# A second weight buffer filled ahead of its place in a soft mixture-of-experts kernel

## The edit

The w2 of the ninth pair gets a buffer too, behind that of its w1. SyncE issues this load once xs_full says that the last couple's slots are in PSUM, and leaves it out where group 2's w2 is loaded. VectorE copies it to slot 0 of the ring behind group 0's w2 stage. The small tiles that shared this space are laid out anew: wide, logit and y_sb1 lie over the two buffers, since they are written later, and the others behind them. The tile late grows from 6520 to 7488 columns.

```diff
-LATE = 6520
+LATE = 7488
...
+        (logit, wide, y_sb1), end = carve(late, 0, [B * NE, B * S, D])
+        assert end <= W1C + W2C, end
+        (h_sb, h_t, act_t, y_sb0, batch_of_row, b2_rows, expert_rows, max_c, den_c, rec_c), end = carve(
+            late, W1C + W2C, [F, F, F, D, B, D, P, B, B, B])
...
+        ahead_w1 = late[:, 0:W1C].rearrange("p (k f) -> p k f", k=KT1)
+        ahead_w2 = late[:, W1C:W1C + W2C].rearrange("p (e t d) -> p e t d", e=2, t=KT2)
...
-            sp.dma_start(ahead, w1_pairs[SLOTS]).then_inc(ahead_loaded, 16)
+            sp.dma_start(ahead_w1, w1_pairs[SLOTS]).then_inc(ahead_w1_loaded, 16)
             sp.wait_ge(yt_full, J * NC)
             load_w2(7, 7)
+
+            sp.wait_ge(xs_full, NC)
+            sp.dma_start(ahead_w2, w2_pairs[SLOTS]).then_inc(ahead_w2_loaded, 16)
...
                     for slot in own:
                         sp.wait_ge(w1_loaded[slot], 16 * (i + 1))
+                        if g == 2 and slot == 0:
+                            continue
                         load_w2(slot, i * SLOTS + slot)
...
                 dve.copy_predicated(y_sb[u], odd.to_broadcast([P, D]), psum[:, 4, D:2 * D]).then_inc(y_ready, 1)
+                if g == 0:
+                    dve.wait_ge(ahead_w2_loaded, 16)
+                    dve.tensor_copy(w2_slot(0), ahead_w2).then_inc(w2_loaded[0][0], 16)
                 if g + 1 < NG:
                     choose_experts(g + 1)
```

More of the change, by code:

```diff
@@ L65, in carve @@
             return views, at
-        (logit, wide, h_sb, h_t, act_t, y_sb0, y_sb1, batch_of_row, b2_rows, expert_rows), end = carve(
-            late, 0, [B * NE, B * S, F, F, F, D, D, B, D, P])
-        moe_end = end
+        (logit, wide, y_sb1), end = carve(late, 0, [B * NE, B * S, D])
+        assert end <= W1C + W2C, end
+        (h_sb, h_t, act_t, y_sb0, batch_of_row, b2_rows, expert_rows, max_c, den_c, rec_c), end = carve(
+            late, W1C + W2C, [F, F, F, D, B, D, P, B, B, B])
+        assert end <= LATE, end
         logit = logit.rearrange("p (b n) -> p b n", b=B)
@@ L81, in tower_kernel @@
         b2_rows = b2_rows[0:NE, :]
-        ahead = late[:, 0:W1C].rearrange("p (k f) -> p k f", k=KT1)
+        ahead_w1 = late[:, 0:W1C].rearrange("p (k f) -> p k f", k=KT1)
+        ahead_w2 = late[:, W1C:W1C + W2C].rearrange("p (e t d) -> p e t d", e=2, t=KT2)
         def w1_slot(k):
@@ L105, in tower_kernel @@
             late, W1C, [J * D, J * D, J * D, 3 * S, J * D, 3 * S, S, S, P, J * P, P, 2 * 2 * DB])
-        (stats, mv, var, rs, tmp, eps, neg_half, small, par, den_y, rec_y, max_c, den_c, rec_c, phi_w), end = carve(
-            late, max(end, moe_end), [36, 12, 8, 8, 8, 6, 8, 16, 2, J * H, J * H, B, B, B, 6])
+        (stats, mv, var, rs, tmp, eps, neg_half, small, par, den_y, rec_y, phi_w), end = carve(
+            late, end, [36, 12, 8, 8, 8, 6, 8, 16, 2, J * H, J * H, 6])
         assert end <= LATE, end
@@ L155, in tower_kernel @@
         b2_loaded = sem("b2_loaded")
-        ahead_loaded = sem("ahead_loaded")
+        ahead_w1_loaded = sem("ahead_w1_loaded")
+        ahead_w2_loaded = sem("ahead_w2_loaded")
         zeroed = sem("zeroed")
@@ L1001, in _ @@
                 if g == 0:
-                    dve.wait_ge(ahead_loaded, 16)
-                    dve.tensor_copy(w1_slot(0), ahead).then_inc(w1_loaded[0], 16)
+                    dve.wait_ge(ahead_w1_loaded, 16)
+                    dve.tensor_copy(w1_slot(0), ahead_w1).then_inc(w1_loaded[0], 16)
                 for part, (t0, t1) in enumerate(((0, 4), (4, KT2))):
```

## The computation

```python
xn = _l2norm(x, axis=2)
logits = jnp.einsum('bmd,dnp->bmnp', xn, phin)
d = jax.nn.softmax(logits, axis=1)
c = jax.nn.softmax(logits.reshape(b_, m_, n_ * p_), axis=-1).reshape(b_, m_, n_, p_)
xs = jnp.einsum('bmd,bmnp->bnpd', xn, d)
h = jax.nn.gelu(jnp.einsum('bnpd,ndh->bnph', xs, w1) + b1[None, :, None, :], approximate=False)
ys = jnp.einsum('bnph,nhd->bnpd', h, w2) + b2[None, :, None, :]
y = jnp.einsum('bnpd,bmnp->bmd', ys, c)
```

## Baseline

| what | before |
|---|---|
| time, median of 3 runs | 318.94 us (318.79 to 320.09) |
| the profiled execution's own time | 319.5 us |
| its span | 317.8 us |
| TensorE (PE) busy | 256.3 us, 81% |
| VectorE (DVE) busy | 189.5 us, 60% |
| ScalarE (ACT) busy | 101.2 us, 32% |
| moved by DMA | 82.05 MB, mean 258 GB/s |
| chain that ended last, by engine | PE 36%, DMA 33%, DVE 12%, ACT 8% |
| mean granted TensorE clock | 0.930 |

### Profiler output for the unedited kernel

One profiled execution on the slowest core, in us unless ns is written; L12 is line 12 of the kernel. 1 busy time (PEld: TensorE's weight loads), 2 busy tenths in 40 slices (PEclk: granted clock), 3 DMA queues, 4 the chain that ended last, 5 costly groups with the idle time before them and its releaser, 6 DMA issues.

```text
span 317.8 us, 5906 instructions
## 1 busy us (share of the span) xinstructions
PE 256.3 (81%) x2381; PEld 177.7 (56%) x2381; DVE 189.5 (60%) x505; ACT 101.2 (32%) x225; POOL 67.8 (21%) x70
## 2 busy tenths in 40 slices
PE   2956697899999889987487993998989692898886
PEld 2944474667767576755333543875656370286435
DVE  6789666686878668384203365767747280185435
ACT  0200446467585856672314235002020110110110
POOL 5730878688443211011000000000000000000000
PEclk9995779999999999999659999899999999699979
DMA  4963175837591000009807999999999999999926
GB/s 77 269 231 121 12 231 143 314 53 297 152 423 48 2 0 2 3 5 385 354 7 281 415 413 426 411 419 425 406 421 417 410 423 416 412 423 408 384 89 200
DMA packets 21852, 82.05 MB, mean 258 GB/s; under 512 B 2592, under 2 KB 8192, under 8 KB 17728
## 3 DMA queue, kind: packets, MB, share of 16 engines
q1 hardware_dynamic: 17360, 77.78, 61.9%
q0 software_dynamic: 1920, 2.36, 3.6%
q10 hardware_dynamic: 2544, 1.53, 1.8%
HBM read 79.89 MB, written 1.77 MB: 257 GB/s over the span
## 4 chain that ended last, share of the span: by engine, by line
PE 36%; DMA 33%; DVE 12%; ACT 8%; issue 6%; POOL 2%; SPq 1%; POOLq 0%; DVEq 0%; ACTq 0%
PE psum L403 33%; DMA ring<-in_L_ffn_w_dram 31%; PE psum L249 3%; ACT ring L1088 3%; ACT ring L1074 2%; DVE late L727 2%; POOL late L380 2%; DMA late<-in_L_tok_tok_table_dram,late 2%; DVE ring L722 1%; ACT late L1097 1%; DVE late L796 1%; ACT ring L1076 1%; DVE late L911 1%; ACT combine_t L1107 1%; DVE late L999 1%
## 5 line engine op out<-in xcount | busy, mean ns | idle before, releaser
L403 PE MATMUL psum<-late 128*128 128x192 f32 (+3 forms) x432 | 81.8, 340 | 8.2 <-DVE late L970 4.0
L403 PEld LDWEIGHTS psum<-late 128*128 128x128 f32 (+1 forms) x432 | 71.1, 203 | 15.8 <-issue 7.3
L403 PE MATMUL psum<-ring 128*32 128x128 f32 (+5 forms) x912 | 67.5, 334 | 12.2 <-ACT ring L1088 5.4
L403 PEld LDWEIGHTS psum<-ring 128*32 128x32 f32 (+3 forms) x912 | 46.2, 154 | 29.8 <-issue 19.8
L403 PE MATMUL psum<-ring,late 128*32 128x384 f32 (+2 forms) x432 | 45.4, 489 | 1.8 <-ACT late L1175 1.8
L403 PE MATMUL psum<-ring,slots_t 128*32 128x384 f32 x384 | 37.5, 544 | 9.3 <-DMA ring<-in_L_ffn_w_dram 7.9
L988 DVE TENSOR_TENSOR hidden<-hidden,psum 128x384 f32<-128x384 f32 x64 | 35.5, 554 | 9.5 <-PE psum L403 4.4
L722 DVE SCALAR_TENSOR_TENSOR ring<-ring,late 128x512 f32<-128x512 f32 x48 | 31.4, 695 | 11.3 <-ACT ring L1088 10.1
L403 PEld LDWEIGHTS psum<-ring,late 128*32 128x32 f32 (+1 forms) x432 | 21.5, 125 | 21.0 <-issue 21.0
L403 PEld LDWEIGHTS psum<-ring,slots_t 128*32 128x32 f32 x384 | 14.2, 121 | 30.6 <-issue 28.9
L249 PE MATMUL psum<-ident,late 128*128 128x128 f32 x112 | 19.1, 288 | 14.9 <-DVE late L999 5.4
(11 more groups left out here) (109 smaller groups left out, 221.6 us busy)
## 6 DMA issues: line engine op xcount, KB each, us to landing
ring<-in_L_ffn_w_dram SPq DMA_DIRECT2D x59, 1152.0 KB, 11.3
ring<-in_L_ffn_w_dram SPq DMA_DIRECT2D x8, 576.0 KB, 6.2
out_dram<-hidden SPq DMA_DIRECT2D x8, 192.0 KB, 2.1
late<-in_L_ffn_w_dram SPq DMA_DIRECT2D x1, 1152.0 KB, 13.4
late<-in_L_tok_tok_table_dram,late POOLq DMA_INDIRECT x16, 3.4
ring<-in_L_tok_type_table_dram SPq DMA_DIRECT2D x1, 192.0 KB, 3.6
ring<-in_L_attn_Wq_dram ACTq DMA_DIRECT2D x2, 96.0 KB
ring<-in_L_attn_Wk_dram ACTq DMA_DIRECT2D x2, 96.0 KB
```

The source lines that it names most:

```text
L403: return pe.matmul(to, of, by, start=start, stop=stop, skip_group_check=True)
```

## On the chip

Faster: a run takes 0.68% less time than it did.

The changed kernel took 317.53 us (median of 20 runs, 314.80 to 318.92) against 319.23 us (median of 20, 317.91 to 321.64) for the kernel before beside it. The ratio is 0.9932, with an interval of 0.9912 to 0.9951, so the change makes the kernel faster by 0.5 to 0.9%. Its profiled execution took 316.07 us, with a span of 314.3 us where it was 317.8 us.

What follows compares the result with a forecast made beforehand. The prediction took the stream of expert weights, with DMA full at 416 GB/s, to bound the kernel once the expert phase runs. 318.94 - 2.84 = 316.1 us; it predicted 316.0 us, range 314.6 to 317.1 us.

Steps and rivals of the forecast that it cites:

- The main step: Expert phase: the full DMA stream sets the pace; moving one 1152 KB load into the 162 to 165 us hole shortens it.
- The size: Full stream, passed on whole at the seventh group's w1 matmuls: 1.18 MB at 416 GB/s, 2.84 us less.
- possible extra gain: Seventh group's w1 stage, 6.54 us against 4.08 us for a like w2 stage: shorter idle time before it may soften that.
- The price: VectorE copy behind the first group's select, like one of 1.40 us, fits 3.03 us idle; load starts some 15 us ahead.
- Nothing of the work after 270.5 us is changed: From the seventh group's w1 matmuls at 270.51 us to the end, the chain runs through TensorE with its work unchanged.
- The rival: TensorE slows in two more stages, 2.46 us each, ending at about 321 us; slower by over 0.5% given 0.04.

## Afterwards

### Why the prediction was right, and how far

**The main step held.** The prediction said that the stream of expert weights sets the pace from 168 us on, and that one load of 1152 KB put into a time when DMA stood still shortens it by 2.84 us (1.18 MB at 416 GB/s). The main cause of the outcome is just this one load. With that load left out of the kernel before, and no other change to its work, the ratio was 0.9919 (0.9891 to 0.9946); the change itself had 0.9932 (0.9912 to 0.9951) in one sitting and 0.9904 (0.9872 to 0.9936) in another. With everything that the change adds (new layout, early load, copy) but the load still in its old place too, there was no gain: 1.0033.

**The size was right behind 168 us.** Counted in the traces from the first load of the full stream to the last combine, the kernels with all loads took 141.34 to 141.36 us and those with one less 138.12 to 138.48 us. That is 3.03 us on the mean, against 2.84 us forecast. Nearly all of it has two parts:

- The seventh group's w1 stage, which waits for the stream, starts 2.60 us earlier on the mean of four traces (102.48 less 99.89 us). This is a little under 2.84 us, and in some of the four traces a part of the stream went slower: in the first trace of the changed kernel the eight loads issued from 199.57 us on took 23.40 us, and in the kernel before those from 203.10 us on took 22.56 us.
- That w1 stage itself is shorter: a mean of 6.61 us with all loads, 6.27 us with one less. The prediction named this as a possible extra gain, from the shorter idle time before the stage. The gain is 0.35 us, but the reason wasn't borne out: with one load less, 4.92 us of idle time left the stage at 6.54 us, as in the kernel before, and 5.79 us of it brought 5.96 us; with two loads less, 3.83 us of it came with 6.94 us. What goes with the stage's length is how long before its start TensorE's clock had fallen to half: by an estimate from the granted clock in windows of 1 us (0.85 from 268 to 269 us in the kernel before; 0.92 and 0.74 from 264 to 265 us in the changed kernel and with two loads less) 1.8 us before the stage of 6.54 us, 3.0 us before that of 5.96 us and 1.0 us before that of 6.94 us. The prediction had no such step, so that the gain came this time is luck.

**The price was right.** The prediction said that VectorE's copy fits into idle time and that the load ahead lands early enough. The copy took 1.35 us and left 1.77 us of VectorE's 3.03 us of idle time. With the load left out and neither early load nor copy, the kernel took 316.39 us, no better than the changed kernel's 315.93 us beside it.

**Right only in part: "Nothing of the work after 270.5 us is changed".** In the profile after, the last group's w2 stage runs at full clock and waits 1.27 us for the last half load in its middle; before, it ran at half clock from about 303 to 306 us and no wait was seen. With that wait it took 5.55 us, instead of 5.77 us. Only with a second load left out were both gone, and the stage took 4.11 us.

**The median lies 0.4 us above the range.** 317.53 us is outside 314.6 to 317.1 us, while the kernel before had 319.23 us in the same runs, 0.3 us above the 318.94 us that the prediction started from. By the ratio, 318.94 us become 316.8 us, inside the range. What remains is a scatter that the range hardly allowed for. The full stream started between 166.85 and 169.40 us in eight traces, whatever the edit, and this follows the clock granted to TensorE in the couples' phase (the work ahead of the experts), told below.

**The rival didn't come.** A slower kernel was to come from two more stages in which TensorE slows down. Behind 168 us, the kernel before has two stages of matmuls with expert weights partly at half clock: the seventh group's w1 and the last group's w2. One trace of the changed kernel has the same two, the other only the first of them, and neither has further ones.

**Open.** Everything added with nothing removed stood 0.8 us above the kernel before, with 1.0 outside its interval. Its trace shows no cost in the full stream: it starts that stream 0.27 us later than the kernel before (168.22 after 167.95 us) and then takes the same 141.36 us. The kernel with the new layout alone had a ratio of 1.0005, and the changed kernel shows no loss against the kernel with the load just left out. The cause of the 0.8 us, or whether it is scatter of the couples' phase, isn't settled.

### What to carry to other kernels

Where a stream is full, the worth of moving one load into a hole is about its bytes over the stream's rate (here 2.84 us forecast and 3.03 us seen), if the stage that waits for the stream has more idle time than that and the rest of the chain hangs on that stage. To measure half a per cent, compare a stretch inside the traces, from one event of the stream to one at the end, beside the medians. Before building a buffer, leave the load out in the kernel before: that shows the whole of the possible gain with an edit of a few lines.

### What the runs showed of the hardware

**The clock of an early phase scatters the whole kernel.** The windows from 40 to 60 us of two executions, a kernel with the new layout alone and then the kernel before with the one load left out (busy us and instructions of PE, PEld, DVE, ACT and POOL, then granted clock, DMA share, GB/s):

```profile
40.00:60.00 20.00, 17.34 (x230) 12.52 (x226) 13.37 (x49) 9.73 (x20) 14.38 (x13) 0.94 0.77 255
```

```profile
40.00:60.00 20.00, 17.83 (x194) 12.89 (x190) 12.49 (x42) 8.31 (x17) 14.29 (x12) 0.78 0.73 239
```

Neither edit changes the work of this phase (the new layout moves some of its small tiles). TensorE is about equally busy, but at a mean clock of 0.94 in the one and of 0.78 in the other. What that costs is seen in the same matmuls of the two, in the same order:

```profile
39.05 7.07 PE L408 MATMUL psum<-ring 32*128 32x256 f32 x96 [0.73 <-ACT ring L1093]
...
54.71 4.15 PE L408 MATMUL psum<-ring 128*32 128x128 f32 x64 [0.50 <-ACT ring L1093]
```

```profile
39.57 8.13 PE L405 MATMUL psum<-ring 32*128 32x256 f32 x96 [0.37 <-ACT ring L1091]
...
57.91 4.15 PE L405 MATMUL psum<-ring 128*32 128x128 f32 x64 [0.50 <-ACT ring L1091]
```

The 96 matmuls take 7.07 us in the one and 8.13 us in the other, and the 64 matmuls start 3.20 us later. The full stream starts at 166.85 and at 169.40 us. Over all eight traces the order of the start is that of this clock, from 0.94 through 0.91 (the kernel before, 167.95 us) and 0.80 (the changed kernel's layout with the load just left out, 168.68 us) to 0.78. The clock is at one of two levels, 1.2 or 2.4 GHz (0.50 and 1.00 in the windows), and a lower mean says that more of the window was at the lower. Why one execution spends more of it there than another isn't shown.

The times of whole runs tend to follow the mean granted clock likewise. The kernel before took 318.43 to 318.87 us in its runs at 0.935 and 321.16 to 321.47 us in those at 0.92, in the same sitting; in the sitting ahead of it the order is looser (318.26 to 319.99 us at 0.925, and 319.43 us in a run at 0.936). Of the 20 runs of the changed kernel, 14 were at or below 0.925, with a median of 318.10 us; the other six had 315.93 us. In the next sitting only one of its six runs was that low, and its median was 315.93 us. The two medians of the same kernel differ by 1.6 us, more than half of the 2.84 us that were to be measured. The Trainium skill, in "TensorE: Matmul & The Clock Gate" (Part 1), says of the slow matmuls at a kernel's start that their number varies from run to run of one kernel, and that for a model they cost under 1% of a usual span. The traces agree in size alone: the stream's starts differ by 2.55 us, 0.8% of 317.8 us, but TensorE has the full clock from 0 to 20 us in all eight, and the slow stretches that vary come later.

**The DMA engines don't end the last load together.** After the change, the windows of the end, in the same columns:

```profile
300.00:300.50 0.50, 0.50 (x12) 0.31 (x8) 0.50 (x1) 0.00 (x0) 0.00 (x0) 1.00 1.04 396
300.50:301.50 1.00, 1.00 (x16) 0.16 (x5) 0.60 (x1) 0.00 (x0) 0.00 (x0) 1.00 0.45 173
301.50:302.30 0.80, 0.03 (x3) 0.00 (x0) 0.00 (x0) 0.00 (x0) 0.00 (x0) 1.00 0.08 32
302.30:302.80 0.50, 0.01 (x2) 0.04 (x3) 0.00 (x0) 0.00 (x0) 0.00 (x0) 1.00 0.00 0
```

From 300.5 us the engines run out of data one after another, and some data moves up to about 302.3 us. TensorE's wait for this load ends at 302.79 us, 0.5 us behind that. In the full stream, where further loads are already issued, the share is 1.01 (240 to 260 us), and no such fall is seen there. The Trainium skill, in "DMA: Bandwidth & Descriptors" (Anatomy of one DMA), puts the fixed cost of a DMA at about 2.0 us, most of it the wait for the write's receipt. It says so for DMAs that GpSimd issues; for this one, which SyncE issued, the trace has only the 0.5 us between the last data and the end of the wait.
